# An attention block with its feed-forward part: the probabilities of tiles 4 to 15 are transposed by DMA from SBUF to SBUF instead of by TensorE

### What does this kernel compute?

```python
# x: (8, 2048, 4096); H = 4096, d = 1024, one head; one batch entry per core
def attn(x):
    qkv = x @ Wqkv + bqkv                       # q, k, v: (2048, 1024) each
    p = softmax(q @ k.T / sqrt(1024))           # 2048 x 2048
    return (p @ v) @ Wo + bo                    # 2048 x 4096
def ffn(x):                                     # 16 groups of 256 columns, permuted
    t = x[:, perm].reshape(-1, 16, 256)
    t = gelu(einsum('bhd,hdm->bhm', t, up))     # 1024 inner columns per group
    return einsum('bhm,hmd->bhd', t, down).reshape(-1, 4096)[:, unperm]
x = x + layernorm(attn(layernorm(x)))
x = x + layernorm(ffn(layernorm(x)))
```

### What was edited?

For tiles 4 to 15 TensorE no longer transposes `probs`, and VectorE no longer moves the result. Instead SyncE starts one DMA transpose per tile, from the whole of `probs` (128 x 2048) to the tile's columns of `attnT`, once the exponentials of the tile are written and, for the first tile of a chunk, once the last chunk's `av` has read `attnT`. From tile 5 on the exponentials of a tile wait for the DMA transpose of the tile before, since there is one `probs`; `av` of a chunk waits for its four transposes. The reciprocal of the row sums stands by itself (`recip`). Loads of q are started one tile ahead of the transposes in the same queue.

```diff
@@ -223,6 +223,7 @@
         s_rsum = sem("rs_done")
         s_T = sem("T_made")
         s_Te = sem("T_out")
+        s_at = sem("probs_transposed")
         s_av = sem("av_made")
         s_ave = sem("av_out")
         s_p = sem("p_made")
@@ -487,8 +488,20 @@
                         h2T[:, 8 * b:8 * b + 8, (t % 2) * 128:(t % 2 + 1) * 128],
                         xf[t % 2][:, b * 1024:(b + 1) * 1024]).then_inc(s_h2T[b].h, 16)
 
+                def probs_transpose(t):
+                    sy.wait_ge(s_ex.h, t + 1)
+                    if t % 4 == 0:
+
+                        sy.wait_ge(s_av.h, 8 * (t // 4))
+                    sy.dma_start_transpose(attnT[:, :, (t % 4) * 128:(t % 4 + 1) * 128],
+                                           probs[:]).then_inc(s_at.h, 16)
+
+                for t in range(4, 8):
+                    load_q(t)
                 for t in range(4, T):
-                    load_q(t)
+                    if t + 4 < T:
+                        load_q(t + 4)
+                    probs_transpose(t)
 
                 sy.wait_ge(s_S.h, T)
                 load_xf(0)
@@ -658,8 +671,6 @@
 
                 def tr(t, half, out):
                     tn.wait_ge(s_ex.h, t + 1)
-                    if t >= 4:
-                        tn.wait_ge(s_Te.h, 2 * t + half)
                     for j in range(8):
                         kt = 8 * half + j
                         i = tn.transpose(out[:, j, :], probs[:, kt * 128:(kt + 1) * 128], ident[:])
@@ -711,9 +722,11 @@
                     if cn == 1:
                         tr(3, 0, ps_a[4])
                         tr(3, 1, ps_a[5])
-                    tn.wait_ge(s_Te.h, 8 * cn)
                     if cn == 1:
+                        tn.wait_ge(s_Te.h, 8)
                         tn.wait_ge(s_vl.h, 64)
+                    else:
+                        tn.wait_ge(s_at.h, 64 * (cn - 1))
                     for d in range(8):
                         av(cn - 1, d)
                     tn.wait_ge(s_ave.h, 8 * cn)
@@ -721,14 +734,9 @@
                         tn.wait_ge(s_wo.h, 128)
                     for tt in range(4):
                         t = 4 * (cn - 1) + tt
-                        if cn < 4:
-                            tr(4 * cn + tt, 0, ps_a[4])
-                            if tt < 3:
-                                scores(4 * cn + tt + 1, 0, (0, 1, 2, 3))
-                                tr(4 * cn + tt, 1, ps_a[4])
+                        if cn < 4 and tt < 3:
+                            scores(4 * cn + tt + 1, 0, (0, 1, 2, 3))
                         for cq in range(8):
-                            if cn < 4 and tt == 3 and cq == 4:
-                                tr(4 * cn + 3, 1, ps_a[4])
                             proj(t, cq)
 
 
@@ -849,8 +857,10 @@
                     if t == 0:
 
                         s.wait_ge(s_g.h, NG1)
+                    elif t <= 4:
+                        s.wait_ge(s_T.h, 2 * t)
                     else:
-                        s.wait_ge(s_T.h, 2 * t)
+                        s.wait_ge(s_at.h, 16 * (t - 4))
                     s.activation(probs[:], ps_s[side][:], AF.Exp, bias=nmax32[:, t % 8:t % 8 + 1],
                                  scale=ISQ, accum_out=sumexp[:, t % 8:t % 8 + 1]).then_inc(s_ex.h, 1)
 
@@ -1008,15 +1018,18 @@
                     v.tensor_scalar(out=nmax32[:, k:k + 1], in0=negmax[:, k:k + 1], scalar1=ISQ,
                                     scalar2=None, op0=ALU.mult).then_inc(s_nm.h, 1)
 
+                def recip(t):
+                    v.wait_ge(s_ex.h, t + 1)
+                    v.reciprocal(rs[:, t % 8:t % 8 + 1],
+                                 sumexp[:, t % 8:t % 8 + 1]).then_inc(s_rsum.h, 1)
+
                 def t_out(t, half, src):
                     n = 2 * t + half
                     v.wait_ge(s_T.h, n + 1)
                     v.tensor_copy(attnT[:, 8 * half:8 * half + 8, (t % 4) * 128:(t % 4 + 1) * 128],
                                   src[:]).then_inc(s_Te.h, 1)
                     if half == 0:
-                        v.wait_ge(s_ex.h, t + 1)
-                        v.reciprocal(rs[:, t % 8:t % 8 + 1],
-                                     sumexp[:, t % 8:t % 8 + 1]).then_inc(s_rsum.h, 1)
+                        recip(t)
 
                 def p_out(t, cq):
                     n = 8 * t + cq
@@ -1127,13 +1140,10 @@
                     for tt in range(4):
                         t = b + tt
                         if cn < 4:
-                            t_out(4 * cn + tt, 0, ps_a[4])
+                            recip(4 * cn + tt)
                             if tt < 3:
                                 smax(4 * cn + tt + 1)
-                                t_out(4 * cn + tt, 1, ps_a[4])
                         for cq in range(8):
-                            if cn < 4 and tt == 3 and cq == 4:
-                                t_out(4 * cn + 3, 1, ps_a[4])
                             p_out(t, cq)
 
                             if t >= 1:
```

### What did one profiled run look like?

How to read it: one execution, slowest core, us unless ns; L and a number is a source line. 1 busy time by engine, 2 the same in 40 slices (tenths; PEclk the granted TensorE clock), 3 DMA queues, 4 the chain that set the end, 5 groups by cost and what they waited for, 6 DMA issues and landing times.

```text
span 1689.9 us, 29124 instructions; the slowest of 8 cores (1681.2 to 1689.9 us)
## 1 busy us (share of the span) xinstructions
PE 1618.1 (96%) x11488; PEld 1101.8 (65%) x11488; DVE 636.9 (38%) x1158; ACT 617.1 (37%) x729; POOL 175.0 (10%) x317
## 2 busy tenths in 40 slices
PE   2799999999999999999999999999899999999995
PEld 2469954888886444444444444444488888888884
DVE  6456400000010000003263471663655566656655
ACT  3235400000000000012243342443576767776775
POOL 4112000000000000000000010110101112111210
PEclk8799999999999999999999999999999999999998
DMA  9997196445775956693022251475897788577855
GB/s 142 158 149 109 29 166 107 69 68 84 106 109 78 140 80 117 126 150 62 7 66 79 63 119 38 98 185 160 193 326 189 197 178 211 178 189 179 208 126 211
DMA packets 143189, 221.61 MB, mean 131 GB/s; under 512 B 91088, under 2 KB 105296, under 8 KB 130768
## 3 DMA queue, kind: packets, MB, share of 16 engines
q0 software_dynamic: 35296, 145.77, 45.2%
q1 hardware_dynamic: 107760, 73.98, 17.6%
HBM read 229.15 MB, written 75.50 MB: 180 GB/s over the span
## 4 chain that ended last, share of the span: by engine, by line
PE 91%; DMA 4%; DVE 3%; SPq 1%; issue 1%; ACT 0%; POOL 0%; DVEq 0%; POOLq 0%; ACTq 0%
PE ps_g L573 27%; PE ps_g L616 13%; PE ps_f L762 12%; PE ps_m L748 12%; PE ps_p L692 11%; PE ps_p L684 7%; PE ps_s L653 7%; DMA ud_sb<-ud_scr 2%; PE ps_t L561 1%; DVE bnst L958 1%; DMA h2T<-xf 1%; PE ps_a L665 1%; SPq L486 1%; DMA xb<-x 1%; DVE obl L1187 0%
## 5 line engine op out<-in xcount | busy, mean ns | idle before, releaser
L573 PE MATMUL ps_g<-h1T,ws 128*128 128x512 bf16 (+1 forms) x2528 | 449.8, 341 | 2.0 <-DVE h1T L985 2.0
L573 PEld LDWEIGHTS ps_g<-h1T,ws 128*128 128x128 bf16 x2528 | 248.5, 99 | 200.0 <-issue 5.3
L914 ACT ACTIVATE midT<-ps_m 128x1024 bf16<-128x1024 f32 x256 | 248.3, 1020 | 117.7 <-PE ps_m L748 117.2
L748 PE MATMUL ps_m<-h2T,ud_sb 128*128 128x256 bf16 x2048 | 246.2, 274 | 3.9 <-ACT midT L914 3.5
L762 PE MATMUL ps_f<-ud_sb,midT 128*128 128x256 bf16 x2048 | 245.3, 273 | 0.0
L692 PE MATMUL ps_p<-wo_sb,oT 128*128 128x512 bf16 x1024 | 224.0, 379 | 1.9 <-ACT oT L860 0.9
L616 PE MATMUL ps_g<-wv,h1T 128*128 128x256 bf16 x2048 | 223.7, 273 | 0.0
L748 PEld LDWEIGHTS ps_m<-h2T,ud_sb 128*128 128x128 bf16 x2048 | 200.7, 98 | 28.7 <-issue 4.4
L762 PEld LDWEIGHTS ps_f<-ud_sb,midT 128*128 128x128 bf16 x2048 | 201.0, 98 | 23.7
L616 PEld LDWEIGHTS ps_g<-wv,h1T 128*128 128x128 bf16 x2048 | 200.4, 98 | 23.4
L692 PEld LDWEIGHTS ps_p<-wo_sb,oT 128*128 128x128 bf16 x1024 | 99.3, 98 | 120.0 <-issue 3.6
(11 more groups left out here) (75 smaller groups left out, 1011.8 us busy)
## 6 DMA issues: line engine op xcount, KB each, us to landing
out<-ob POOLq DMA_DIRECT2D x56, 512.0 KB, 4.0
xb<-x POOLq DMA_DIRECT2D x64, 256.0 KB, 15.6
u<-x POOLq DMA_DIRECT2D x16, 1024.0 KB, 11.5
x_scr<-u POOLq DMA_DIRECT2D x16, 1024.0 KB, 6.6
xf<-x_scr SPq DMA_DIRECT2D x16, 1024.0 KB, 7.2
ud_sb<-ud_scr SPq DMA_DIRECT2D x16, 1024.0 KB, 25.8
xq<-x_scr POOLq DMA_DIRECT2D x56, 256.0 KB, 6.0
ws<-wq POOLq DMA_DIRECT2D x8, 1024.0 KB, 32.3
```

The source lines that it names most:

```text
L573: i = tn.matmul(ps_g[n % 4][:, 0:width], ws[w][:, ct, :], h1T[cn][:, ct, lo:lo + width], start=(ct == 0), stop=(ct == CT - 1))
L748: i = tn.matmul(ps_m[h][:, mi, :], up_sb[gi][:, kt, mt, :], h2T[:, 2 * gi + kt, :], start=(kt == 0), stop=(kt == 1))
L914: s.activation(midT[gg % 2][:, 4 * h:4 * h + 4, :], ps_m[h][:], AF.Gelu).then_inc(s_gel.h, 1)
```

### How long did it take before?

| what | before |
|---|---|
| lowest, median and highest of 3 runs | 1689.89, 1925.48, 2013.76 us |
| the profiled execution: its time | 1691.42 us |
| the profiled execution: span of its slowest core | 1689.9 us (all cores 1681.2 to 1689.9) |
| TensorE matmul busy (PE) | 1618.1 us, 96% |
| VectorE busy (DVE) | 636.9 us, 38% |
| ScalarE busy (ACT) | 617.1 us, 37% |
| GpSimd busy (POOL) | 175.0 us, 10% |
| DMA queue q1, started from engines (hardware_dynamic) | 107760 packets, 73.98 MB, 17.6% of 16 engines |
| mean granted TensorE clock of a core | 0.983 to 0.991 |

### What happened to the run time?

The kernel now needs 0.64% less time.

| what | after |
|---|---|
| time, median of 7 runs | 1680.39 us |
| the kernel before, median of 7 runs | 1690.67 us |
| ratio of the two | 0.9936, 95% interval 0.9924 to 0.9948 |
| the profiled execution: its time | 1679.47 us |
| the profiled execution: span of its slowest core | 1677.9 us (all cores 1672.4 to 1677.9) |

The ratio stands for 10.8 us (8.8 to 12.8), a gain of 0.64% that is clear of the noise. The comparison leaves out disturbed executions, in which some cores ran at a lower granted clock.

What follows compares the result with a forecast made beforehand. TensorE was taken as the chain itself between two products of attention, so its transposes leaving it leave the total: 1689.9 - 11.3 = 1678.6 us, with the DMA transposes hidden. Predicted 1680 us, between 1670 and 1708.

Steps and rivals of the forecast that it cites:

- The sum: Whole kernel: 1689.9 us before, less 11.3 us of transposes leaving TensorE, gives 1678.6 us if nothing waits.
- What leaves: TensorE's chain in attention: 24 groups of eight transposes go, 21 x 0.45 + 3 x 0.61 = 11.3 us.
- VectorE's 24 moves out of PSUM: VectorE in attention: these moves go too, but TensorE did not wait for them, so nothing was counted.
- A DMA transpose of 128 x 2048: Twelve come in attention, each about 10 us, twice the 5.1 us median of half the size; off the chain if in time.
- The room of 18.5 us for a transpose: Per tile in attention: period 20.7 us, shared with exponentials of 2.0 us, leaves about 18.5 us; at 10 us nothing waits.
- The way to the other side: Attention: beside x traffic transposes take about 25 us, losing some 68 us, 1747 us; slower by over 2%: chance 0.13.

### Why was the prediction right?

The prediction was 1680 us, and the measured time is 1680.39 us. The mechanism held; that the numbers agree to 0.4 us is in part luck. The sum stood at 1678.6 us: it took 0.5 us too much away and started from a span of 1689.9 us, where the median before was 1690.67, and it was rounded up to 1680. The main cause of the outcome is that TensorE's own 192 transposes left its chain of waits: with them put back beside the DMA transposes, and VectorE still moving nothing, the kernel took 1690.96 us, 1.0003 of the kernel before.

- What leaves: 24 groups of eight transposes at 0.45 us, 0.61 for the first of a chunk, 11.3 us together. Right, but for 0.16 us in each of three chunks: the 0.61 holds a restart after the wait for ScalarE, which the scores now pay (7.07 instead of 6.91 us). 11.3 less 0.5 is 10.8 us; the ratio says 10.8, and the attention stretch in the two traces 10.7.
- VectorE's 24 moves out of PSUM counted for nothing: right, by the same run. VectorE's busy time fell by 12.7 us, and no time came from that.
- A DMA transpose of 128 x 2048 estimated at twice the median of one of half the size, 10 us: somewhat too long. They landed after 4.3 us with no other transfer beside them and after about 8.1 us beside the load of x. With the transposes left out altogether the kernel took 1681.81 us, so they cost nothing that can be measured.
- The room of 18.5 us for a transpose (a tile's period of 20.7 us less 2.0 for the exponentials): too strict, on the safe side. It would be the room if every tile before had used up its own. Here each chunk begins with slack, since the exponentials of a tile are needed only when the next scores overwrite the half of PSUM that they read: the exponentials of tile 9 ended at 943.3 us, and those of tile 10 had to end only when the scores of tile 11 began, at 972.95, which leaves 29.6 less 2.2, about 27 us for the transpose between. The last one of the chunk, issued at 984.8, was needed at 1014.4, 29.6 us later. With the transposes started some 8 us later the exponentials waited 19.6 us for them in one chunk of the slowest core and TensorE 2.2 us in another, and the kernel still took 1680.34 us.
- The way to the other side, transposes of about 25 us and a time of 1747 us: the mechanism is real, its condition didn't come about. With each transpose done three times in a row, about 24 us by the landing of 8.1 us in the changed kernel, the kernel took 1762.05 us.

The same reasoning failed for a kernel with each DMA transpose done twice. I expected the pairs to stay hidden at 2 x 8.1 = 16.2 us, and the kernel took 1718.88 us. The step that failed was to add up landings as if one did not depend on when it starts. On the slowest core a pair took up to 38.5 us beside the store and the load of x, and attention 399.8 us instead of 357.8; another core lost nothing. With nearly all of these loads and stores cut away, the doubled transposes landed after 4.5 us at the median, attention took 357.7 us, and TensorE waited for no transpose on any core.

### What carries over to other kernels?

Where one engine is the chain from end to end, what it stops doing is worth its pieces on the chain, minus the restart that the next piece inherits; what other engines are spared is worth nothing. Work moved to DMA is free as long as it lands in its room; count that room from the two points where the result is needed and the input is ready, not from a mean period. Take the landing time in the traffic in which it will run, and look at every core: here a transpose started ahead of the load and store of x landed after about 8 us on all cores, and one started behind them after 7 to 11 us on some and up to 18 on the slowest.

### What did the runs show of the hardware that was not expected?

A DMA transpose from SBUF to SBUF of 128 x 2048 in bf16 (512 KB) landed 4.2 to 4.3 us after its issue with no other transfer in flight, 8.1 us when started just ahead of a load of 1 MB, and in a pair beside a store and a load of 1 MB each up to 23.6 us on the slowest core and 32.1 on another. The instruction itself held the SyncE queue for 1.5 to 3.1 us in the changed kernel, and for up to 12.6 us with the tripled transposes. With doubled transposes the loads and stores of x were slower too. Between 925 and 1000 us the cores' median landings were 10.1 to 17.0 us, against 8.2 to 10.8 in the changed kernel, 7.4 to 10.3 without any DMA transposes, and 6.6 to 10.0 in the kernel before. So the single transposes may have delayed them by a microsecond or so, which the time does not show.

By the Trainium skill, "Advanced Engine Details and Errata", section "X-Bar Transpose (TRN2)", transposing DMAs are as fast as plain ones, at an expected 350 to 400 GB/s for a core; an estimate from that page is 1.3 to 1.5 us for 512 KB. The comparison with a plain DMA fits: plain stores of 512 KB landed after 4.6 us at the median in the changed kernel, in other traffic. The rate does not carry over to one transpose: 4.3 us with nothing beside it is 122 GB/s, issue and fixed cost included, and for a single one the measurement decides. No run here shows the rate of a long row of them.

The Trainium skill, "VectorE: DVE Perf Modes", section "The three transpose paths", gives 390 ns for a 128 x 128 block on TensorE and 1309 ns by DMA. In this kernel eight blocks in a row took 0.45 us of TensorE's chain, 56 ns each, and sixteen blocks in one DMA 4.3 us, 0.27 us each. The ranking is the page's, the figures per block are far lower in a row; and what decided was neither figure but which engine was the chain.

After the long waits of the kernels with doubled and tripled transposes TensorE resumed at half of its clock. These are windows of the tripled one (from:to, length, busy us and count of each engine, granted clock, DMA share, GB/s); a product with v that began in the second one took 30.6 us instead of 27.64, which is part of why the tripled kernel lost 81.7 us where I had expected 64:

```profile
1024.00:1047.00 23.00, 10.93 (x51) 4.78 (x49) 6.45 (x14) 5.90 (x6) 1.41 (x3) 0.85 1.08 115
1051.50:1056.00 4.50, 4.38 (x11) 1.61 (x12) 0.16 (x1) 2.02 (x2) 0.00 (x0) 0.50 0.00 0
1056.00:1080.00 24.00, 24.00 (x110) 10.69 (x108) 0.00 (x0) 4.18 (x7) 0.00 (x0) 0.97 0.00 1
```

The granted clock of 0.50 in the second row is the lower level, 1.2 GHz; in the window before it TensorE was busy for 10.93 of 23 us.
